# Moving the output projection directly behind the scores in an attention block's turn

### What is the reference?

```python
# x: (4, 256, 256); Wq, Wk, Wv: (256, 16*128); Wo: (16*128, 256); all float32
h = layernorm(x) * (1 + ca) + sa
q, k, v = (split_heads(h @ W) for W in (Wq, Wk, Wv))       # 16 heads of 128
scores = q @ k.T * 128 ** -0.5 + mask                      # window of 64, 16 global tokens
attn = softmax(scores) @ v
x = x + ga * (join_heads(attn) @ Wo)
h = layernorm(x) * (1 + cb) + sb
x = x + gb * ((silu(h @ w_gate.T) * (h @ w_up.T)) @ w_down.T)
```

### What does the change do?

The call of the output projection goes from the end of the turn to the place directly behind the scores. On GpSimd the split of its weights goes from behind turn 3's normalisation to ahead of it, with a new addition of one column into a new tile, `pool_turn`, in front of it; the count of chained steps goes up ahead of the normalisation.

```diff
+        pool_turn = sb("pool_turn", [P, 1])
...
+                    done += 1
+                    if i == 3:
+                        pool.tensor_tensor(pool_turn[:, :], wo_raw[:, 0, 0:1], wo_raw[:, 0, 1:2], ALU.add)
+                        split_o(pair, base + done)
                     normalise(UNITS * pair + i, i)
-                    done += 1
                     if i == 2 and not last_pair:
                         split_qk(pair + 1, 0, base + done)
-                    elif i == 3:
-                        split_o(pair, base + done)
...
-                    else:
+                    elif i != 3:
                         done -= 1
...
                     scores(n, c0, i)
+                    if i % 2 == 0 and not (first_pair and i < 4):
+
+                        project_out(B * pair + (i - 4) // 2, n - 2, pair if i >= 4 else pair - 1, i)
                     if first_pair and i == 0:
...
                     for c in chunks[early:]:
                         chunk(c_base + c, c_pair, c_half, c)
-                    if i % 2 == 0 and not (first_pair and i < 4):
-
-                        project_out(B * pair + (i - 4) // 2, n - 2, pair if i >= 4 else pair - 1, i)
```

### What did one profiled run look like?

One profiled execution on the slowest core, in us unless ns is written; L12 is line 12 of the kernel. 1 busy time (PEld: TensorE's weight loads), 2 busy tenths in 40 slices (PEclk: granted clock), 3 DMA queues, 4 the chain that ended last, 5 costly groups with the idle time before them and its releaser, 6 DMA issues.

```text
span 399.6 us, 8584 instructions
## 1 busy us (share of the span) xinstructions
PE 383.1 (96%) x2812; PEld 358.2 (90%) x2812; DVE 256.5 (64%) x812; ACT 199.5 (50%) x538; POOL 190.0 (48%) x282
## 2 busy tenths in 40 slices
PE   1989999999999999999999999999999699999996
PEld 1668999999998999999999999899999599999996
DVE  4775766666666666666666666666777857752543
ACT  1356555555555555556555555656555434242420
POOL 0668752565255436624553564256347455322340
PEclk9999999999999999999999999999999789999999
DMA  7610024000300110030003000200100000000001
GB/s 246 214 57 1 27 80 148 2 26 2 119 0 26 48 70 26 0 118 0 26 0 118 0 26 8 110 26 0 39 2 1 2 0 2 2 27 2 28 1 54
DMA packets 7616, 16.82 MB, mean 42 GB/s; under 512 B 932, under 2 KB 2220, under 8 KB 7468
## 3 DMA queue, kind: packets, MB, share of 16 engines
q1 hardware_dynamic: 7024, 14.97, 11.5%
q10 hardware_dynamic: 572, 1.59, 1.1%
HBM read 15.50 MB, written 1.06 MB: 41 GB/s over the span
## 4 chain that ended last, share of the span: by engine, by line
PE 92%; DVE 4%; DMA 2%; ACT 1%; issue 1%; ACTq 0%; DVEq 0%
PE bank L195 28%; PE bank L196 27%; PE bank L197 27%; DMA wmod_sb<-in_wmod 2%; PE bank L493 2%; PE bank L496 2%; PE bank L494 2%; PE bank L495 2%; PE bank L436 1%; PE bank L410 1%; DVE hT_lo L814 1%; DVE root L796 0%; PE bank L418 0%; DVE acc L807 0%; DVE root L797 0%
## 5 line engine op out<-in xcount | busy, mean ns | idle before, releaser
L686 ACT ACTIVATE prob<-prob,nmax 128x176 f32<-128x176 f32 (+1 forms) x128 | 59.9, 469 | 88.9 <-DVE nmax L871 88.9
L284 POOL TENSOR_TENSOR prob<-prob,rinv 128x176 f32<-128x176 f32 x64 | 30.7, 479 | 132.9 <-DVE rinv L879 132.9
L885 DVE TENSOR_TENSOR pT_lo<-bank,pT_hi 128x432 fp32r<-128x432 f32 x64 | 38.9, 607 | 30.4 <-ACT pT_hi L692 30.4
L195 PE MATMUL bank<-hT_hi,wqk_hi 128*128 128x512 f32 x128 | 53.6, 418 | 0.1
L196 PE MATMUL bank<-hT_lo,wqk_hi 128*128 128x512 f32 x128 | 50.2, 392 | 0.0
L197 PE MATMUL bank<-hT_hi,wqk_lo 128*128 128x512 f32 x128 | 50.0, 391 | 0.0
L859 DVE TENSOR_TENSOR qkT_lo<-bank,qkT_hi 128x512 fp32r<-128x512 f32 x64 | 43.7, 683 | 6.5 <-ACT qkT_hi L679 6.5
L692 ACT ACTIVATE pT_hi<-bank 128x432 fp32r<-128x432 f32 x64 | 33.8, 528 | 25.0 <-PE bank L496 25.0
L871 DVE CUSTOM_DVE_ANT_0 prob<-bank,mask_sb 128x176 f32<-128x176 f32 (+1 forms) x128 | 43.6, 378 | 0.1
L679 ACT ACTIVATE qkT_hi<-bank 128x512 fp32r<-128x512 f32 x64 | 38.1, 595 | 10.3 <-PE bank L197 10.3
L879 DVE RECIPROCAL rinv<-rsum 128x2 f32<-128x2 f32 x64 | 10.6, 166 | 46.7 <-ACT prob L686 46.6
(11 more groups left out here) (118 smaller groups left out, 1215.7 us busy)
## 6 DMA issues: line engine op xcount, KB each, us to landing
wqk_raw<-in_wattn SPq DMA_DIRECT2D x8, 512.0 KB, 4.8
wffn_raw<-in_wffn SPq DMA_DIRECT2D x8, 384.0 KB, 3.2
wv_raw<-in_wattn SPq DMA_DIRECT2D x8, 256.0 KB, 4.9
wo_raw<-in_wattn SPq DMA_DIRECT2D x8, 256.0 KB, 2.7
wmod_sb<-in_wmod SPq DMA_DIRECT2D x2, 512.0 KB, 8.8
gates_bc<-gates_scratch ACTq DMA_DIRECT2D x1, 1024.0 KB, 4.8
out<-acc SPq DMA_DIRECT2D x8, 128.0 KB, 2.0
x_sb<-in_x SPq DMA_DIRECT2D x2, 256.0 KB, 4.7
```

Of the source, the lines that this page charges most:

```text
L195: pe.matmul(psum, a_hi, b_hi, start=first, stop=False)
L284: pool.tensor_tensor(prob[:, r, 0, 0:REACH], prob[:, r, 0, 0:REACH], rinv[:, r, 0:1].broadcast_to([P, REACH]), ALU.mult)
L686: act.activation(p, p, ACT.Exp, bias=nmax[:, i % 2, t:t + 1], scale=-1.0, accum_out=rsum[:, i % 2, t:t + 1]).then_inc(exp_done, 1)
L885: dve.tensor_tensor(lo, pT_bank[:, 0:S + REACH], f(hi), ALU.subtract).then_inc(pT_lo, 1)
```

### How fast was the old version?

| what | value |
|---|---|
| time, median of 3 runs (lowest, highest) | 402.17 us (401.93, 402.5) |
| profiled execution, its span | 401.41 us, 399.6 us |
| TensorE (PE) busy | 383.1 us, 96% |
| VectorE (DVE) busy | 256.5 us, 64% |
| ScalarE (ACT) busy | 199.5 us, 50% |
| GpSimd (POOL) busy | 190.0 us, 48% |
| mean granted TensorE clock | 0.991 |
| PE's share of the chain that ended last | 92% |
| wo matmuls, L195: number, mean | 128, 302 ns |
| normalisation, L284: mean of one | 479 ns |

### What was predicted before the run?

The prediction took TensorE, busy 96% of the span, to set the time. 26 stalls x 0.8 = 21 us, less a little in the tail, took 402 us to 422.5 us, range 417 to 427.

### Faster or slower?

Slower: a run takes 5.9% more time than it did.

The changed kernel takes 425.96 us (425.82 to 426.1), before it was 402.17 us: a ratio of 1.0591, with a 95% interval of 1.0573 to 1.0609, or 23.8 us more. Both times are medians of four runs. The forecast was 422.5 us, with a range of 417 to 427. The profiled execution has a span of 424.2 us, 24.6 more than before; the mean granted TensorE clock is 0.992 against 0.991, so the clock has no part in it.

The account below looks back on a forecast made before the run.

Parts of the forecast that it names:

- TensorE bounds, so there is nothing for the move to gain: Steady turns: TensorE is busy 96% of the span, so moving the projection saves no work and has hardly a wait to fill.
- A stall of about 0.8 us, because the copies start from the transposes' end and can't catch up: Even turns: the attend, due at 214.57 without the projection, can't start before pT_lo ends at 215.34; stall about 0.8 us.
- 26 times: The stall comes in turns 4 and 6 of pair 0 and four turns of each of pairs 1 to 6.
- Pair 7 costs nothing, as its chunks lie behind the transposes, and the tail even gives a little back: Last pair: no stall, VectorE bounds at its end; the projection starts sooner in the tail, a little off the 21 us.
- Splitting the weights ahead of turn 3's normalisation costs nothing: GpSimd, turn 3: the split of about 2 us makes the normalisation end about 0.7 us later, at no cost.
- A later mask pass could make the stall longer: VectorE: a mask pass pushed behind the addition could make the stall a little longer; no size of its own given.
- The strongest way to the other side: Copies deliver pT_lo in under 0.7 us, or other gaps close; time stays at 402 us. Chance of the same: 0.02.

### Why was the prediction right in its direction and mechanism, and 3.5 us short?

The main cause, shown: the output projection's 1.49 us on TensorE stood between the four transposes of the probabilities and the weighted sum of the values (the attend) that reads their copies. ScalarE and VectorE need 1.2 us from the last transpose to the end of the copies. Without the projection only 0.7 us of scores are there to cover them, and TensorE stands still. It does so once for each of the 26 even turns of the first seven pairs that have a projection, 0.843 us each, 21.9 us of the 23.8. With the projection left in its new place and the turn's one chunk put behind the transposes instead, the kernel took 402.56 us beside 402.61 before.

Point by point:

- "TensorE bounds, so there is nothing for the move to gain": right. The steady turns of before had no wait that an earlier projection could fill.
- "A stall of about 0.8 us, because the copies start from the transposes' end and can't catch up": right. The copies took 1.21 us after the change and 1.22 before, and started 0.04 us after the transposes both times. The idle time is 0.78 us. The term was a little too small, since only the idle time was counted: the attend's second matmul then comes 0.20 us after the first instead of 0.12. The Trainium skill, page "TensorE: Matmul & The Clock Gate", section "Step-by-step: what each phase is for", says that weight loads are pulled ahead of matmuls in flight. The trace agrees: in the stream the attend's loads start before the matmul in front of them has ended, and after the stall the first one starts at 232.86, 0.03 us before its own matmul, where in the stream it is 0.11 us.
- "26 times": right. The profile lists exactly 26 such waits, and 26 x 0.843 us is 21.9 us against the 26 x 0.8 = 20.8 us of the forecast, 1.1 us more.
- "Pair 7 costs nothing, as its chunks lie behind the transposes, and the tail even gives a little back": wrong. Pair 7 does not have the stall of the pairs ahead, but it lost about 1.4 us in the trace, where the forecast had taken some 0.5 us off for the tail. That makes 1.9 us, by the trace the largest part of the shortfall. With the projection early in pair 7 alone the kernel took 403.28 us beside 402.61, a loss of 0.3 to 1.6 us by the interval. The step that failed looked only for the wait that the pairs ahead have. The projection had also covered the copies of the chunk in front of it, and had itself been far behind the copy oT_lo that it reads. In its new place it waits 0.20 us for oT_lo: the mask starts 1.0 us later behind the scores, and by the trace that is because the chunk's copies and the addition now come just ahead of it. That VectorE bounds at the end of the pair was right: there TensorE waits for pT_lo in both kernels, 2.8 us before and 3.1 after.
- "Splitting the weights ahead of turn 3's normalisation costs nothing": right. With this part alone the kernel took 402.65 us, a ratio of 1.0007 (0.9993 to 1.0021).
- "A later mask pass could make the stall longer": not so in the first seven pairs. The mask does start later against the attend, by 1.02 instead of 0.39 us, but with the chunk behind the transposes it is 1.35 us and there is no loss. Nor is it the move that puts the addition ahead of the mask: the kernel before has that order too (the addition starts at 215.85, the mask at 216.45), and from pT_lo's end to the mask it is 1.11 us before and 1.12 after.
- The strongest way to the other side, copies done within 0.7 us or gaps that close elsewhere, did not come about: the copies' time is the same to 0.01 us.

Of the 24.6 us between the two profiled spans, 21.9 are the 26 stalls and 1.4 pair 7; 0.84 lie ahead of the first scores, which the change doesn't touch, and 0.4 come after the last unit. What makes these last two was not tried. The medians are 23.8 us apart, so they have room for the other three (21.9, 1.4 and 0.4) and not for the 0.84, which may be no more than the scatter of single executions. So the 3.5 us by which the forecast was short are about 1.1 of the 26 stalls, 1.9 of pair 7 and 0.4 behind the last unit, by the traces.

### What carries over to other kernels?

When TensorE never waits, ask of each block of its work what it covers: which copies start at the end of the work ahead of it, how long they take, and what is left to cover them when the block goes. Here moving independent work was free in the steady turns as long as enough stayed between a producer and its consumer: one chunk of 1.4 us put in the projection's place took the ratio from 1.0591 to 0.9999. Check that for every pair of producer and consumer that the block stood between, and in the last iteration too, whose order differs.

### What did the runs show of the hardware?

A wait that ends just in time is not free. In the kernel with half of the projection moved, the attend's operand was ready 0.02 us before the matmul was due. It still cost 0.08 us of start and 0.08 us to the next matmul, since the weight load, due 0.11 us ahead of the matmul, could begin only then. By the trace that is 0.14 us net, 26 times, 3.7 us; the kernel took 406.1 us beside 402.61.

The busy share of TensorE's matmuls doesn't show this. The same 100 us of before, of the kernel with half of the projection moved, and of the changed kernel (columns: window, PE, PEld, DVE, ACT and POOL busy with their counts, clock, DMA share, GB/s):

```profile
190.00:290.00 100.00, 100.00 (x740) 93.96 (x739) 66.39 (x215) 56.39 (x162) 49.96 (x82) 1.00 0.11 35
```

```profile
190.00:290.00 100.00, 100.00 (x732) 93.32 (x731) 65.36 (x212) 56.12 (x160) 51.23 (x85) 1.00 0.10 31
```

```profile
190.00:290.00 100.00, 93.80 (x677) 86.47 (x676) 60.86 (x199) 52.83 (x148) 45.04 (x77) 1.00 0.12 39
```

The second window has PE at 100.00 like the first, with 732 matmuls instead of 740, and its weight loads' time fell from 93.96 to 93.32 us. The Trainium skill, page "Perfetto Trace Analysis", section "Identifying the Most-Contended Engine", says that the matmuls' busy share is no good measure of how close TensorE is to its limit, and advises, beside the work done, the weight loads' busy share. The first two windows agree with it, as far as windows that are equal in time but not in turns can be compared.

The 26 equal gaps are what the Trainium skill, page "Perfetto Trace Analysis", section "Optimization Strategy", calls consistent bubbles, which it says can mean that there is not enough room for the buffers. Here it was another cause: the order alone closed them, with no buffer added (402.56 us).
